# Taking all dummy matrix products out of an attention and mixture-of-experts layer

## The chip, the cores and the metric

The kernel runs on all 8 cores of one Trainium2 chip (two dies of four cores). Each core takes 2 of the 16 sequences and works alone; no data goes from core to core. The time of an execution is that of its slowest core. The metric is the median device time of several executions, in microseconds (us).

## The reference

The reference is one transformer layer with the normalisation behind each half. Input x is 16 sequences of 512 tokens with 128 channels.

```python
qkv = x @ Wqkv + bqkv                       # 16 heads of 8 channels
q, k = rope(q), rope(k)
scores = where(causal, q @ k.T * 8 ** -0.5, -inf)
x = layernorm(x + softmax(scores) @ v @ Wproj + bproj)
c = top 4 of 16 experts out of the 2 best of 4 groups, by softmax(x @ gate_w.T)
y = sum over experts e of c[e] * (silu(x @ w1[e]) * (x @ w3[e])) @ w2[e]
z = (silu(x @ ws1) * (x @ ws3)) @ ws2
x = layernorm(x + y + z)
```

None of the dummy products is part of this: they multiply a tile of zeros by itself and their result is never read.

## The kernel before

**Opening.** For each of its two sequences a core forms q, k and their copies with channels turned for the rotary embedding (names q, qr, k, kr), each as three products of split operands (lines 890 to 892, 128x512), and then v by four plain products (line 901; the trace has two matrix instructions for each). VectorE adds the bias and applies cosine and sine (line 1160), adds the two halves (L504), and forms the low part of the second sequence's input (`xtl`, L1136), for which TensorE waits before it opens the second sequence. VectorE, ScalarE and GpSimd split q and k into bf16 parts, and DMA queues of SyncE and ScalarE lay the parts out as rows of `qs` and `kz`.

**Attention.** The 16 heads are worked in 8 groups j = 0 to 7 of four heads. Scores are computed twice. `score_first` (L993) makes a score unit that VectorE reduces to row maxima over a causal mask (`reduce_first`, L1199); ten units make a group. The maxima are split on GpSimd (`split_max`, L694 to L700), turned by TensorE (item "m", L923), copied by ScalarE (L832) and laid by a DMA of SyncE into spare rows of `qs` (L621). `score_second` (L1018) then makes the transposed scores with the maximum already taken off, ScalarE takes the exponential (L856), GpSimd masks the diagonal (L682), and `weigh` (L1036) multiplies by v into the bank psO.

**Order.** TensorE's instructions are written out by slots: `for j in range(-MAX_AHEAD, NG)` with five slots u each. Slots with j of -2 and -1 hold first scores alone (the table `FIRST_ENDS` says how many units), slot (-1, 2) the item of group 0. From j = 0 on a slot has one `score_second` and, between one and three, first score units for later groups; `weigh(j - 1, u)` begins with j = 1. Score units of number 16 and above take turns in two banks (`FIRST_BANK`), so a unit waits until VectorE has reduced the one two places ahead of it.

**Dummy products.** `keep_warm(bank, n)` issues n products of the zero tile `noughts` (128x128 by 128x512, bf16; L954). Eight (`WARM[0]`) stand ahead of the opening products, four (`WARM[1]`) behind the opening, and one (`FILL`) in several places of the slots: in slots of j < 0 with u > 0 once, and once ahead of each further score unit, and in each slot of j = 0 once. That gives 15 in j < 0 and 5 in j = 0, 20 in all. They write psB while it is free and psO before the first `weigh` starts it afresh; nobody waits for them but the instructions behind them on TensorE. VectorE clears `noughts` first of all (L1130).

**After attention** come the projection, the norm, the router and the experts; no dummy product stands there.

Of the kernel before, what the change touches and what calls it, by code (L numbers as in the profile page):

```python
# [192 lines left out]
    return sum(not is_shared(k) and (k in WEIGHT_ON_VECTOR) == (m in WEIGHT_ON_VECTOR) for k in range(m))  # L193

WARM = (8, 4)
FILL = 1

HIDDEN_BANKS = 3
NARROW_FROM = 12  # L200
# [78 lines left out]
def layer_kernel(nc, x, xt_in, wqk_in, wv_in, bqkv, wproj, bproj, gwt_in, w1_in, w3_in, w2_in, consts, out):  # L279
    with ExitStack() as ctx:  # L280
# [606 lines left out]
        def _(pe):  # L887
# [63 lines left out]
            def keep_warm(bank, n):  # L951

                for _ in range(n):
                    nc.tensor.matmul(bank, noughts[:, 0:P], noughts[:, :], start=True, stop=True)  # L954

            pe.wait_ge(noughts_ready, 1)
            keep_warm(psB[1][:, 0:T], WARM[0])
            for b in range(B):
# [11 lines left out]
            pe.wait_ge(roped_ready[1], 1)  # L971
            keep_warm(psB[0][:, 0:T], WARM[1])
            pe.wait_ge(v_ready, B)
# [4 lines left out]
            def score_first(j, unit):  # L978

                g, b = j % G, j // G  # L980
                n = A_UNITS * j + unit
                if unit == 0 and g == 0:
                    pe.wait_ge(qk_loaded[b], QK_LOADS)
                if n == 0:

                    for side in range(2):
                        pe.wait_ge(rope_ready[side], 2 * B)
                if bank_read(n):

                    pe.wait_ge(a_reduced, bank_read(n))  # L990
                for h, qt, col in first_scores(unit):
                    width = P * (qt + 1)
                    last = nc.tensor.matmul(first_bank(n)[:, col:col + width],  # L993
                                            qs[b][half(h), g, h // 2, P * qt:P * qt + P], kz[b][half(h), g, h // 2, 0:width],
                                            start=True, stop=True)
                last.then_inc(a_scored, 1)
# [61 lines left out]
            for j in range(-MAX_AHEAD, NG):  # L1058
                for u in range(UNITS):
# [5 lines left out]
                    if j < 0 and u or j == 0:  # L1065
                        keep_warm(psO[:, :], FILL)
                    if u == UNITS - 1 and (j, u) in ITEM_AT_SLOT:
# [3 lines left out]
                    for n in units[1:]:  # L1071
                        if j < 0 and u:
                            keep_warm(psO[:, :], FILL)
                        score_first(*divmod(n, A_UNITS))
# [389 lines left out]
```

## Time and profile before

| | us |
|---|---|
| median of 3 executions | 173.89 (173.51 to 174.08) |
| the profiled execution | 170.21 |
| span of its slowest core, core 5 | 168.3 |
| fastest core of it, core 2 | 163.2 |
| TensorE busy on core 5 | 142.2 (84%) |
| VectorE busy on core 5 | 124.8 (74%) |

### The profile page before, as it was taken

How to read it: one execution, taken by the hardware profiler on the slowest of the kernel's cores; microseconds unless marked ns; L12 is line 12 of the kernel's file. 1: busy time of each engine (PE TensorE's matmuls, PEld its weight loads, DVE VectorE, ACT ScalarE, POOL GpSimd, SP SyncE). 2: the span in 40 equal slices, each digit the busy share in tenths (PEclk: the TensorE clock that was granted, in tenths of full speed). 3: DMA queues.
4: the chain of work that ended last, by engine and by line, in shares of the span. 5: the costliest groups of instructions: out<-in, count | busy, mean ns of one | idle time of the engine just before them, and what ended most of it. 6: DMA issues, size and time to landing. Idle time of an engine off the chain costs nothing.

```text
span 168.3 us, 2677 instructions; the slowest of 8 cores (163.2 to 168.3 us)
## 1 busy us (share of the span) xinstructions
PE 142.2 (84%) x840; PEld 66.3 (39%) x840; DVE 124.8 (74%) x466; ACT 76.9 (46%) x108; POOL 69.2 (41%) x134
## 2 busy tenths in 40 slices
PE   7678595999999979798999698699977999999910
PEld 2456121123132323133333244287645666555200
DVE  4489699987698999959999728239947966555482
ACT  2324200446278876639376977642247232122301
POOL 8633613653324497828735555005329300004200
PEclk9999999555599999879999999999999999999985
DMA  5937740243501541000000000049800000000012
GB/s 142 227 76 219 224 121 0 61 133 94 189 3 15 152 129 47 7 0 3 0 5 4 3 4 0 8 104 240 161 0 0 0 2 0 0 0 4 6 56 62
DMA packets 9686, 10.52 MB, mean 62 GB/s; under 512 B 1548, under 2 KB 7564, under 8 KB 9660
## 3 DMA queue, kind: packets, MB, share of 16 engines
q1 hardware_dynamic: 8520, 9.49, 21.7%
q10 hardware_dynamic: 1152, 0.85, 2.1%
q8 instruction: 7, 0.11, 0.3%
q14 instruction: 7, 0.06, 0.2%
HBM read 6.54 MB, written 0.56 MB: 42 GB/s over the span
## 4 chain that ended last, share of the span: by engine, by line
PE 50%; DVE 36%; issue 5%; ACT 3%; ACTq 2%; DMA 1%; POOL 1%; SPq 0%; DVEq 0%; POOLq 0%
DVE psA L1199 12%; PE psO L1092 8%; PE psA L993 7%; PE psO L1036 7%; PE psB L1018 4%; PE psM L896 3%; PE psB L890 3%; PE psB L892 3%; PE psB L891 2%; PE psM L901 2%; DVE psB L1199 2%; PE psA L890 2%; DVE mx L1199 2%; PE psB L1105 2%; PE psA L892 2%
## 5 line engine op out<-in xcount | busy, mean ns | idle before, releaser
L1199 DVE CUSTOM_DVE_ANT_0 psA<-psA,mask 128x384 f32<-128x384 f32 (+2 forms) x112 | 51.9, 520 | 8.2 <-PE psA L993 8.1
L856 ACT ACTIVATE probs<-psB 128x1024 f32<-128x1024 f32 x40 | 40.5, 1028 | 17.7 <-PE psB L1018 17.3
L682 POOL TENSOR_SCALAR_AFFINE_SELECT probs<-probs 128x256 f32<-128x256 f32 (+1 forms) x56 | 23.6, 439 | 24.8 <-ACT probs L856 24.8
L993 PE MATMUL psA<-kz,qs 64*128 64x384 bf16 (+2 forms) x112 | 28.4, 341 | 6.0 <-DVE mx L1199 3.9
L1036 PE MATMUL psO<-probs,v 128*9 128x512 f32 (+3 forms) x256 | 24.2, 459 | 0.0
L1018 PE MATMUL psB<-qs,kz 64*128 64x128 bf16 (+3 forms) x128 | 19.7, 333 | 0.4 <-DMA qs<-mrows 0.3
L993 PEld LDWEIGHTS psA<-kz,qs 64*128 64x128 bf16 x112 | 8.1, 98 | 29.1 <-DVE mx L1199 23.6
L1092 PE MATMUL psO<-scratch,w2s 128*128 128x512 f32 x34 | 17.4, 607 | 1.0 <-DVE scratch L596 1.0
L1199 DVE DVE_READ_ACCUMULATOR2_ANT mx<- 128x1 f32 x128 | 17.8, 139 | 0.0
L871 ACT ACTIVATE scratch<-psB 128x512 f32<-128x512 f32 x11 | 6.6, 600 | 14.9 <-PE psB L892 14.8
L557 POOL TENSOR_TENSOR small<-small 128x4 f32<-128x4 f32 x3 | 0.6, 199 | 20.4 <-DVE small L547 20.3
L1018 PEld LDWEIGHTS psB<-qs,kz 64*128 64x128 bf16 x128 | 5.9, 98 | 7.6 <-issue 4.2
L871 ACT ACTIVATE scratch<-psA 128x512 f32<-128x512 f32 x7 | 4.2, 598 | 9.9 <-PE psA L892 9.7
L954 PE MATMUL psO<-noughts 128*128 128x512 bf16 x20 | 8.5, 474 | 0.0
L1092 PEld LDWEIGHTS psO<-scratch,w2s 128*128 128x128 f32 x34 | 5.9, 188 | 5.3 <-DVE scratch L596 2.5
L832 ACT COPY mrows<-psM 48x128 bf16<-48x128 bf16 x8 | 2.1, 258 | 12.3 <-PE psM L923 12.2
L1199 DVE CUSTOM_DVE_ANT_0 psB<-psB,mask 128x512 f32<-128x512 f32 (+3 forms) x16 | 7.4, 528 | 0.0
L1036 PEld LDWEIGHTS psO<-probs,v 128*9 128x9 f32 x256 | 4.1, 89 | 7.9 <-issue 7.4
L890 PE MATMUL psB<-xh,w1h 128*128 128x512 f32 x11 | 6.8, 615 | 0.0
L694 POOL CAST mparts<-mx 128x16 bf16<-128x16 f32 x8 | 1.6, 195 | 11.7 <-DVE mx L1199 11.7
L896 PE MATMUL psM<-identf,ot 128*128 128x128 f32 x32 | 5.6, 302 | 0.9 <-ACT ot L795 0.9
L1397 DVE TENSOR_TENSOR qs<-scratch,psB 128x512 f32<-128x512 f32 x5 | 3.3, 686 | 3.2 <-PE psB L892 3.2
(175 smaller groups left out, 259.4 us busy)
## 6 DMA issues: line engine op xcount, KB each, us to landing
qs<-parts SPq DMA_DIRECT2D x12, 128.0 KB
probs<-bounce_c SPq DMA_DIRECT2D x2, 640.0 KB, 9.9
kz<-parts SPq DMA_DIRECT2D x9, 128.0 KB
scratch<-in_w SPq DMA_DIRECT2D x2, 576.0 KB, 5.8
w2s<-in_w SPq DMA_DIRECT2D x1, 576.0 KB, 4.5
xt<-in_xt SPq DMA_DIRECT2D x2, 256.0 KB, 5.3
xb<-in_x SPq DMA_DIRECT2D x2, 256.0 KB, 6.3
probs<-bounce_c SPq DMA_DIRECT2D x2, 256.0 KB, 5.6
```

The lines of the kernel that those rows point to most:

```text
L682: return nc.gpsimd.affine_select(out=ap, in_=ap, compare_op=ALU.is_ge, fill=0.0, base=0, pattern=[[0, heads], [1, P]], channel_multiplier=-1)
L856: nc.scalar.activation(probs[:, j % 2, u, :], psB[(UNITS * j + u) % 2][:, :], ACT.Exp, scale=SCALE).then_inc(exp_done, 1)
L871: nc.scalar.activation(s[n % S_BUFS], hidden_bank(n, 0), ACT.Silu).then_inc(silu_ready, 1)
L890: nc.tensor.matmul(dst, weights_h, right_h, start=start, stop=False)
L892: return nc.tensor.matmul(dst, weights_l, right_h, start=False, stop=stop)
L896: last = nc.tensor.transpose(bank[:, P * t:P * t + P], source[t], identf[:, :])
L954: nc.tensor.matmul(bank, noughts[:, 0:P], noughts[:, :], start=True, stop=True)
L993: last = nc.tensor.matmul(first_bank(n)[:, col:col + width], qs[b][half(h), g, h // 2, P * qt:P * qt + P], kz[b][half(h), g, h // 2, 0:width],
L1018: last = nc.tensor.matmul(psB[n % 2][:, col:col + T - P * kt], kz[b][half(h), g, h // 2, P * kt:P * kt + P], qs[b][half(h), g, h // 2, P * ...
L1036: last = nc.tensor.matmul(psO[32 * h:32 * h + VCOLS, P * kt:T], v[j // G][:, kt, HG * (j % G) + h, :], probs[:, j % 2, unit, at:at + T - P ...
L1092: nc.tensor.matmul(psO[:, :], w2s[:, at], hidden_values(m), start=first, stop=last).then_inc(y_added, 1)
L1199: last = nc.vector.tensor_tensor_reduce(out=scores_at, in0=scores_at, in1=mask[:, T - width:T], scale=1.0, scalar=MASKED, op0=ALU.add, op1 ...
```

## The change

Both constants are set to zero, so `keep_warm` issues nothing anywhere. The clearing of `noughts` and the wait of TensorE for it stay.

```diff
-WARM = (8, 4)
-FILL = 1
+WARM = (0, 0)
+FILL = 0
```

## Rows read from the trace of the kernel before

**Rows 1.** The page: busy totals, then tenths busy in 40 slices (PEclk: granted clock).
```profile
PE 142.2 (84%) x840; PEld 66.3 (39%) x840; DVE 124.8 (74%) x466; ACT 76.9 (46%) x108; POOL 69.2 (41%) x134
PE   7678595999999979798999698699977999999910
DVE  4489699987698999959999728239947966555482
PEclk9999999555599999879999999999999999999985
```
**Rows 2.** The view of all cores: span and mean granted clock.
```profile
core 0: 164.9 us, clock 0.945
...
core 5: 168.3 us, clock 0.923
core 6: 167.8 us, clock 0.922
core 7: 165.0 us, clock 0.956
```
**Rows 3.** Core 5, the tile noughts: minimum, median, maximum ns, first and last start.
```profile
L954 PE MATMUL psO<-noughts x20: 379/390/634, 20.5 to 40.8; 128*128 128x512 bf16 x20
...
L954 PE MATMUL psB<-noughts x12: 379/631/631, 1.2 to 17.8; 128*128 128x512 bf16 x12
```
**Rows 4.** Core 5, TensorE in order of time: start us, us, line, operation.
```profile
1.24 3.59 PE L954 MATMUL psB<-noughts 128*128 128x512 bf16 x8 [1.24 <-DVE noughts L1130]
6.28 0.77 PE L890 MATMUL psA<-xth,wqkh 128*128 128x512 f32 x1 [1.45 <-DVE wqkl L1141]
6.84 0.63 PE L891 MATMUL psA<-xtl,wqkh 128*128 128x512 f32 x1
7.27 0.63 PE L892 MATMUL psA<-xth,wqkl 128*128 128x512 f32 x1
...
9.28 0.40 PE L891 MATMUL psB<-xtl,wqkh 128*128 128x512 f32 x1
9.52 0.39 PE L892 MATMUL psB<-xth,wqkl 128*128 128x512 f32 x1
...
19.99 0.39 PE L993 MATMUL psA<-kz,qs 64*128 64x512 bf16 x2 [1.83 <-DVE v L1169]
...
52.16 1.05 PE L1036 MATMUL psO<-probs,v 128*9 128x512 f32 x8
```
**Rows 5.** Core 6, the same view.
```profile
6.28 0.47 PE L890 MATMUL psA<-xth,wqkh 128*128 128x512 f32 x1 [1.45 <-DVE wqkl L1141]
...
19.39 0.39 PE L993 MATMUL psA<-kz,qs 64*128 64x512 bf16 x2 [2.00 <-issue]
```
**Rows 6.** Core 0, the same view.
```profile
6.38 0.77 PE L890 MATMUL psA<-xth,wqkh 128*128 128x512 f32 x1 [1.55 <-DVE wqkl L1141]
...
20.34 0.40 PE L993 MATMUL psA<-kz,qs 64*128 64x512 bf16 x2 [2.04 <-issue]
...
43.29 1.05 PE L1036 MATMUL psO<-probs,v 128*9 128x512 f32 x8
...
50.93 1.05 PE L1036 MATMUL psO<-probs,v 128*9 128x512 f32 x8
```
**Rows 7.** Core 5 by stretches: busy us by engine, granted clock, DMA share, GB/s.
```profile
20.00:28.00 8.00, 7.19 (x34) 1.93 (x34) 7.48 (x33) 0.29 (x1) 1.29 (x2) 1.00 0.31 88
28.00:32.32 4.32, 3.10 (x10) 0.69 (x11) 4.32 (x19) 1.14 (x3) 3.07 (x6) 0.68 0.01 3
32.32:43.45 11.13, 11.03 (x44) 3.10 (x45) 9.61 (x43) 6.27 (x8) 4.87 (x12) 0.50 0.52 143
43.45:46.70 3.25, 2.86 (x15) 0.41 (x14) 1.76 (x9) 0.83 (x2) 1.19 (x5) 0.51 0.33 127
46.70:52.16 5.46, 5.12 (x50) 1.73 (x50) 4.97 (x21) 4.37 (x7) 1.95 (x6) 1.00 0.01 2
```
**Rows 8.** Core 5, the chain that ended last: start us, us, what.
```profile
30.43 1.84 DMA qs<-mrows
...
33.35 0.54 PE psO L954
...
40.87 0.54 PE psO L954
```

## The prediction

> **What bounds the kernel now.** I read the page's slices first, then the view of all cores, then TensorE in order of time, core by core, and last the chain of waits through the stretches that hold dummies. The slices show TensorE and VectorE both near full through attention, and a hole in the granted clock, four slices at half level, from about 30 us on [rows 1]. The cores end 3.4 us apart between core 0 and core 5, and the mean clock goes with it: 0.945 and 0.956 on cores 0 and 7, 0.923 and 0.922 on cores 5 and 6 [rows 2]. So what counts is the slowest core, and the slowest is the one that spent most time at the low level. 32 dummies stand in the trace, 12 into psB and 20 into psO [rows 3]. Three stages hold them.
>
> Opening, 1.2 to 20 us on core 5. Eight dummies run at the low level from 1.24 for 3.59 us, TensorE idles 1.45 us, and the first product starts at 6.28. What bounds here is a ping-pong between the products and VectorE's rotary work, then the layout of rows by DMA. First scores start at 19.99 [rows 4].
>
> Scores alone, 20 to 32.3 us. VectorE is busy 7.48 of 8.00 us and then 4.32 of 4.32 [rows 7]: it is the bound, and the way from the first maxima over a 1.84 us DMA [rows 8] sets when group 0 starts.
>
> Group 0, 32.32 to 43.45 us. TensorE is busy 11.03 of 11.13 us, at a clock of 0.50, VectorE 9.61 [rows 7]. Here TensorE is the bound, and dummies stand on the chain itself.
>
> **The change part by part.** I count on core 5 and on core 6, which lie 0.5 us apart; the slower of the two after the change is the new time.
>
> *The five dummies of group 0.* Four of the five stand on the chain with 0.54 us each (first and last in [rows 8]): 4 x 0.54 = 2.16 us of the chain goes. What is late next is VectorE: it idles only 11.13 - 9.61 = 1.52 us of this stage [rows 7]. So the gain is at most 1.5 us; it is less because a second score still keeps TensorE off the first scores that VectorE waits for, in each of five slots. I take 1.2 us. Bounds: 0.5 and 1.5 us if the clock is as low as before; were TensorE alone the bound, 2.2 us.
>
> *The 15 dummies of the stage ahead.* VectorE covers them [rows 7]. Without them a clock that falls early costs little: from 20 to 28 us TensorE's 7.19 us still had some ten dummies in them and lay under VectorE's 7.48 [rows 7], so first scores alone, at twice their length, should lie under it too. Cost 0; bounds -0.2 and +0.3 us (the latter one first score at the low level and a start that nothing hides). If the cover were gone, 15 x 0.32 to 0.54 us would be won, but it is not.
>
> *The four behind the opening.* TensorE waits in any case until 19.99 (idle 1.83 us behind them [rows 4]). Nothing is queued behind them that could start earlier. Cost 0, bounds 0 and +0.1.
>
> *The eight ahead of the opening.* They end ahead of the first product with 1.45 us to spare, so as work they cost nothing. The question is the clock. On core 5 the first products start 0.43 us apart (6.84, 7.27) and the last of the sequence 0.24 us apart (9.28, 9.52) [rows 4]: six products or so went by at the low level in spite of the dummies. On core 0 the first product also took 0.77 us; on core 6 it took 0.47, the high level [rows 5, 6]. From first product to first score: core 6 19.39 - 6.28 = 13.11 us with none at the low level; core 5 19.99 - 6.28 = 13.71 us with about six; core 0 20.34 - 6.38 = 13.96 us with about nine. That is 0.10 us for each low product, half the 0.2 us that it takes longer, since VectorE hides the rest. Without dummies I take all twelve at the low level on a core that was warm: 12 x 0.095 = 1.1 us. Core 5 loses 0, since its first half was low and its own products brought the level back; core 6 loses 1.1. Bounds for a core that was warm: 0 (DMA and VectorE hide it) and 12 x 0.2 = 2.4 us (nothing hidden).
>
> A sentence apart on the Trainium skill. Its page "TensorE: Matmul & The Clock Gate", section "Why this matters for your kernels", says to warm TensorE up with products before the work that counts and to leave no long idle gap between bursts; read plainly it speaks for the dummies in all three stages. The trace agrees on core 6's opening only: on cores 0 and 5 the dummies bought nothing, and in group 0 TensorE was busy 11.03 of 11.13 us and the level stayed at 0.50 [rows 4 to 7]. By the page the sum would lose the low level's cost everywhere; that is the second rival below.
>
> *The way back to full clock.* Core 5 got the high level back at 46.7, some 3.25 us into the products with v; the last dummy was by then 5 us past [rows 7, 8]. So it is the real work that brings it back, and that stays. Group 1 took 52.16 - 43.45 = 8.71 us on core 5 and 50.93 - 43.29 = 7.64 us on core 0, which had the high level throughout [rows 4, 6, 7]: 1.07 us for 3.25 us at the low level, 0.33 us each. Without dummies in group 0 TensorE comes less filled into the products with v, and I allow 1 us more at the low level: +0.3. Bounds 0 and +1.1 us (once more the same wait). Core 0 loses its early return, 1 to 1.5 us, but has 3.4 us in hand.
>
> *Sum.* Core 5: 168.3 - 1.2 + 0.3 = 167.4. Core 6: 167.8 + 1.1 - 1.2 + 0.3 = 168.0. The slowest core goes from 168.3 to 168.0 us, -0.3. Around the span lie 170.21 - 168.3 = 1.9 us, which do not change, so the profiled execution would take 169.9. The median of the runs is 3.7 us above that execution; I carry the difference over: 173.89 - 0.3 = 173.6 us.
>
> **The rivals.**
>
> *Forecast: the two cancel.* The dummies of group 0 give 1.2 us to every core, the missing warm-up takes 1.1 us from those which had it, and the slowest is now one of these. Own range: opening 0.8 to 1.4, group 0 0.9 to 1.5, way back 0 to 0.6, so -0.7 to +1.1 around core 6's 167.8, against the old 168.3: -1.2 to +0.6, of which I keep 173.1 to 174.3.
>
> *Slower: the level is lost and comes back late.* One mechanism: the dummies had kept TensorE nearer to what brings the high level back; without them it falls earlier on all cores and returns a step later in group 1. Place: 20 to 50 us. Price: 1.1 for the return as above, opening at the upper part of its bound, 1.5, against a gain of 1.0 in group 0 on core 6: 167.8 + 1.5 + 1.1 - 1.0 = 169.4, +1.1 on 168.3, so 175.0 us. For it: core 5 held the high level from 20 to 28 us with dummies in the stream [rows 7], and nothing shows that it would without. Against it: core 5 lost the level at 30 us with the dummies in place. It decides from the point where the return lies over 1.5 us later than before. The page named above would have it so, at about this price.
>
> *Faster: the slowest core never profited from them.* In this execution the slowest core had a low opening anyway. If the slowest core is mostly one of that kind, the loss of the opening falls on cores that have time in hand, and the 1.2 to 1.5 us of group 0 stay whole; with VectorE also starting its units earlier: -1.5, 172.4 us. For it: core 5, the slowest, gains 1.2 by itself. Against: core 6 is 0.5 us behind it and loses 1.1.
>
> *The change doesn't do what it says* can't be here: with zero counts no L954 instruction is issued.
>
> **How the numbers follow.** Forecast 0.36, slower 0.38 as a whole side, faster 0.26; within the slower side the mechanism above has 0.30, and 0.08 go to sizes of the opening near its upper bound. About 0.3% (0.5 us) is what a measurement of this kernel can tell from no change. The forecast's own range reaches past 0.5 us by a little on both sides, so of its 0.36 I leave 0.32 within 0.3%: faster 0.30, same 0.32, slower 0.38. No single case beats the forecast's 0.36. The range: low end 172.2 (the faster rival with a little more), high end 175.8 (the slower rival with the opening at 2.3 of its 2.4 bound: 0.8 more). The likeliest case alone: 173.1 to 174.3.
>
> **What would show it.** In the profile of the changed kernel: no row L954. Opening: on all cores the first products start 0.43 us apart, and from first product to first score it takes about 14.2 us; 13.1 on some core would prove the warm-up idle, over 15 would prove it dear. Scores alone: from the first L993 to the first L1018 12.3 us as now (32.32 - 19.99), with VectorE above 0.9 busy, whatever the clock. Group 0: from the first L1018 to the first L1036 about 9.9 us instead of 11.13, VectorE idle under 0.5 us. Group 1: 8.7 to 9.0 us, on all cores alike, cores 0 and 7 too. The cores should lie closer together than now. I am wrong if group 0 doesn't shorten, if the high level is not back by 50 us, or if it is lost again behind 50 us on more cores than before, for which I have counted nothing.

## The result, and the profile after

The ratio of the changed kernel to the kernel before is 1.020, 95% interval 1.015 to 1.024: slower, by some 2%. The medians of twelve executions each say far less: 173.75 us (171.34 to 174.18) after 173.60 (169.73 to 174.28), 0.1%. The two don't measure the same thing. The kernel before took 169.7 to 170.5 us four times and 172.8 to 174.3 eight times, a lower and an upper mode; the changed one took 171.3 once and 172.9 to 174.2 eleven times. The ratios here and below leave out executions in which a die ran at a lower clock than the other, and those over 1.5% above the fastest of their kernel, so by that rule this ratio sets eight executions of the changed kernel (171.3 to 173.9 us) against only the four of the lower mode before. So 1.020 is the distance from the lower mode before to the upper mode after, while the median of the kernel before lay in the upper mode already. The means of all twelve are 172.6 and 173.5 us, 0.5% apart. The upper mode was there before; the change makes it nearly certain.

The page of the changed kernel, slowest core (core 0): busy totals, then tenths in 40 slices.

```profile
PE 138.6 (81%) x808; PEld 64.8 (38%) x808; DVE 124.9 (73%) x466; ACT 77.1 (45%) x108; POOL 69.2 (40%) x134
...
PE   0578385698998979899889879779977999999910
...
DVE  4489599989647699977999826446965984564482
...
PEclk9999855555555899969999999999999999999995
```

The 32 dummies are gone (808 matrix products after 840), VectorE's work is the same, and the hole in the granted clock is twice as wide as in [rows 1]: eight slices instead of four. The view of all cores of the same execution:

```profile
core 0: 171.8 us, clock 0.866
core 1: 167.1 us, clock 0.905
core 2: 166.2 us, clock 0.913
core 3: 167.4 us, clock 0.901
core 4: 165.1 us, clock 0.916
core 5: 170.7 us, clock 0.867
core 6: 167.0 us, clock 0.904
core 7: 171.6 us, clock 0.865
```

Three cores stand apart from five. The five lie at 165.1 to 167.4 us, under the slowest of [rows 2]; the three, all at a mean clock of 0.865 to 0.867, lie at 170.7 to 171.8 us, and the longest of them makes the time. Over the twelve executions 30 of 96 cores had a mean clock of 0.881 or less, and eleven executions held at least one.

Core 0 by stretches (scores alone in two pieces, group 0, group 1 in two pieces, group 2): length, busy us of TensorE, its weight loads, VectorE, ScalarE, GpSimd, granted clock, DMA share, GB/s.

```profile
20.00:28.00 8.00, 6.65 (x22) 1.56 (x22) 6.92 (x31) 0.38 (x1) 1.16 (x1) 0.50 0.33 93
28.00:32.90 4.90, 2.21 (x9) 0.49 (x7) 4.90 (x21) 1.16 (x3) 3.20 (x6) 0.50 0.01 3
32.90:42.70 9.80, 8.89 (x39) 2.90 (x39) 9.36 (x43) 5.96 (x8) 4.87 (x12) 0.50 0.55 167
42.70:46.00 3.30, 2.88 (x16) 0.42 (x15) 1.81 (x9) 1.16 (x2) 1.19 (x5) 0.50 0.27 110
46.00:54.60 8.60, 8.06 (x49) 2.07 (x49) 5.23 (x21) 5.26 (x7) 2.57 (x6) 0.50 0.17 45
54.60:65.30 10.70, 9.59 (x73) 2.97 (x72) 9.18 (x43) 7.20 (x10) 5.05 (x11) 0.86 0.22 55
```

And core 4, one of the five, in the same view:

```profile
32.90:42.70 9.80, 8.90 (x43) 2.90 (x47) 9.36 (x42) 5.97 (x8) 4.88 (x12) 0.50 0.50 137
42.70:46.00 3.30, 2.80 (x16) 0.43 (x15) 1.81 (x9) 1.25 (x2) 1.19 (x5) 0.62 0.55 199
46.00:54.60 8.60, 8.29 (x77) 2.79 (x77) 7.87 (x33) 6.64 (x9) 3.64 (x11) 1.00 0.27 72
```

Compare with [rows 7]. Group 0 is 9.8 us long instead of 11.13, with VectorE now the bound (9.36 of 9.80). Both cores enter the products with v (L1036) at 42.7 us and at the low level. Core 4 has the high level from 45.2 us. Core 0 does the same work at the low level through the whole of group 1 and into group 2; the clock rises at 57.5 us. Group 1 costs it 12.0 us (42.71 to 54.68) where core 5 of the kernel before took 8.71 [rows 4, 7]; TensorE is the bound, with VectorE busy 5.23 of 8.60 us. A core like this, which gets the high level back only at 53 us or later, is called late below.

The opening of core 0, TensorE in order of time:

```profile
6.28 0.76 PE L890 MATMUL psA<-xth,wqkh 128*128 128x512 f32 x1 [6.28 <-DVE wqkl L1141]
6.84 0.63 PE L891 MATMUL psA<-xtl,wqkh 128*128 128x512 f32 x1
7.27 0.63 PE L892 MATMUL psA<-xth,wqkl 128*128 128x512 f32 x1
...
9.78 0.39 PE L892 MATMUL psB<-xth,wqkl 128*128 128x512 f32 x1
...
20.34 0.61 PE L993 MATMUL psA<-kz,qs 64*128 64x512 bf16 x2 [2.92 <-issue]
```

The first products run at the low level (0.43 us apart), as on core 0 of [rows 6] in spite of its dummies; the ninth, at 9.78 us, has the high level. First scores start at 20.34 us on both.

### The profile page after: what moved, and what is told of

Its sections match the earlier page's. It is cut to its first block, busy times and chain, and to the rows that moved or that the text cites. A ratio compares the mean times of both kernels' runs of the same rounds, so it can differ in the third digit from the quotient of the medians.

```text
span 171.8 us, 2613 instructions; the slowest of 8 cores (165.1 to 171.8 us)
## 1 busy us (share of the span) xinstructions
PE 138.6 (81%) x808; PEld 64.8 (38%) x808; DVE 124.9 (73%) x466; ACT 77.1 (45%) x108; POOL 69.2 (40%) x134
## 4 chain that ended last, share of the span: by engine, by line
PE 48%; DVE 41%; issue 5%; ACT 3%; ACTq 1%; DVEq 0%
DVE psA L1199 15%; PE psO L1092 8%; PE psO L1036 8%; PE psA L993 7%; DVE psB L1199 4%; PE psB L1018 4%; PE psM L896 3%; DVE mx L1199 3%; PE psM L901 2%; PE psA L890 2%; PE psB L892 2%; PE psB L890 2%; PE psB L891 2%; PE psB L1105 2%; PE psA L892 2%
## 5 line engine op out<-in xcount | busy, mean ns | idle before, releaser
L993 PE MATMUL psA<-kz,qs 64*128 64x384 bf16 (+3 forms) x112 | 31.2, 376 | 8.5 <-DVE mx L1199 5.2
L1036 PE MATMUL psO<-probs,v 128*9 128x512 f32 (+3 forms) x256 | 26.0, 490 | 0.0
L1018 PE MATMUL psB<-qs,kz 64*128 64x384 bf16 (+3 forms) x128 | 21.3, 353 | 1.3 <-DMA qs<-mrows 1.3
L1018 PEld LDWEIGHTS psB<-qs,kz 64*128 64x128 bf16 x128 | 6.5, 102 | 8.7 <-issue 3.8
L890 PE MATMUL psA<-xth,wqkh 128*128 128x512 f32 x4 | 2.3, 573 | 8.0 <-DVE wqkl L1141 6.3
L1036 PEld LDWEIGHTS psO<-probs,v 128*9 128x9 f32 x256 | 4.1, 89 | 9.1 <-issue 8.5
```

The lines of the kernel that those rows point to most:

```text
L890: nc.tensor.matmul(dst, weights_h, right_h, start=start, stop=False)
L993: last = nc.tensor.matmul(first_bank(n)[:, col:col + width], qs[b][half(h), g, h // 2, P * qt:P * qt + P], kz[b][half(h), g, h // 2, 0:width],
L1018: last = nc.tensor.matmul(psB[n % 2][:, col:col + T - P * kt], kz[b][half(h), g, h // 2, P * kt:P * kt + P], qs[b][half(h), g, h // 2, P * ...
L1036: last = nc.tensor.matmul(psO[32 * h:32 * h + VCOLS, P * kt:T], v[j // G][:, kt, HG * (j % G) + h, :], probs[:, j % 2, unit, at:at + T - P ...
```

## The experiments

The dummies were put back in parts. The opening has 8 + 4 of them, the stretch of scores alone (ahead of group 0) 15, group 0 five. Theory A: those of group 0 make the level come back early; without them a core may miss it at the first products with v and stay low into group 2. Rivals: those ahead of group 0 do it (B), or those of the opening (C). In every kernel of this section but e7 and e9 `FILL` is split in two constants (for e1, e2, e3, e8 and e10 only the constants are shown further down, written in one line):

```diff
-                    if j < 0 and u or j == 0:
-                        keep_warm(psO[:, :], FILL)
+                    if j < 0 and u:
+                        keep_warm(psO[:, :], FILL_AHEAD)
+                    if j == 0:
+                        keep_warm(psO[:, :], FILL_GROUP0)
```

**Only group 0** (e1):

```diff
-WARM = (8, 4)
-FILL = 1
+WARM, FILL_AHEAD, FILL_GROUP0 = (0, 0), 0, 1
```

> Only the five dummies of group 0 stand; the eight and four of the opening and the 15 ahead of group 0 are out. Theory A (the dummies of group 0 bring the full clock back early, or ready it to come back at the first products with v, on those cores that would otherwise miss it there and stay low until 57 us): few cores with a mean clock of 0.86 to 0.88, one in ten or fewer against 30 of 96 in the changed kernel; group 0 about 11.1 us again on cores that are low; the median near that of the kernel before, within 0.5%, and the lower mode (170 to 171 us) in about half of the executions. Rival B (the dummies ahead of group 0 do it, by holding the level until 28 us): late return on about three cores of ten as in the changed kernel, and 173.8 us or more, since group 0 is 1.3 us longer besides. Rival C (the opening does it): the same as B.

**Only ahead of group 0** (e2):

```diff
+WARM, FILL_AHEAD, FILL_GROUP0 = (0, 0), 1, 0
```

> Only the 15 dummies ahead of group 0 stand. Theory A: the share of cores with the late return stays near 30 in 96, median 173.5 to 174, as in the changed kernel. Rival B: one core in ten or fewer returns late, and with group 0 at 9.8 us this is the fastest of the three, about 169 to 170 us. Rival C: as A.

**Only the opening** (e3):

```diff
+WARM, FILL_AHEAD, FILL_GROUP0 = (8, 4), 0, 0
```

> Only the eight and the four dummies of the opening stand. Theory A: the first scores start up to 1.1 us earlier on the cores that the eight warm up, the late return stays at about 3 cores in ten, the median is 173 to 174. Rival C (the opening decides): late return on one core in ten or fewer, about 169 us.

Measured: in nearly all timed executions of these three, and of the kernel before beside them, some cores show a third level, a granted clock of 0.81 (cores 2 to 5 of e1's profile from 18 us on), and take 176 us or more. They set the medians, 182.8 (e1), 182.6 (e2) and 182.7 (e3) beside 183.2 us of the kernel before, so the medians that were expected could not be tested. Cores at that level are left out of every count below. The others can be read core by core. In e1's profile, with group 0's dummies, none of the four that are left returned late, and core 0 had the level back ahead of the first product with v (43.1 us). Core 0 of e1, two pieces of group 0 and then group 1:

```profile
32.80:40.60 7.80, 7.28 (x32) 2.26 (x34) 6.79 (x29) 4.37 (x6) 3.48 (x9) 0.50 0.40 116
40.60:43.10 2.50, 2.02 (x18) 0.69 (x16) 2.50 (x15) 1.73 (x3) 1.41 (x3) 1.00 1.02 369
43.10:50.70 7.60, 6.88 (x64) 2.13 (x63) 6.86 (x27) 5.26 (x8) 3.14 (x10) 1.00 0.12 32
```

With the opening's dummies alone, core 5 of e3, group 0, group 1 and group 2:

```profile
31.84:41.60 9.76, 8.89 (x39) 2.91 (x39) 9.32 (x42) 5.90 (x8) 4.87 (x12) 0.50 0.55 178
41.60:53.60 12.00, 11.05 (x66) 2.50 (x66) 7.15 (x29) 6.52 (x8) 3.76 (x11) 0.50 0.11 27
53.60:64.30 10.70, 9.59 (x73) 2.96 (x72) 9.18 (x43) 7.20 (x10) 5.13 (x11) 0.87 0.36 89
```

It is core 0 of the changed kernel over again, 12.0 us for group 1, although its opening was warmed and its first scores came at 19.44 us. Two of the six cores that are left were late. Rival C falls. For e2 one core of eight was late (53.6 us) and none returned inside group 0; as B would have one or fewer late, e2's profile does not decide between A and B. The late one, core 3, in group 1:

```profile
43.13:54.88 11.75, 10.65 (x65) 2.48 (x64) 6.89 (x29) 6.27 (x8) 3.70 (x11) 0.55 0.14 39
```

**The kernel before again** (e7, no edit) and **two dummies in each slot of group 0, none elsewhere** (e8, the edit below):

```diff
+WARM, FILL_AHEAD, FILL_GROUP0 = (0, 0), 0, 2
```

> The kernel before unchanged, for eight more cores in a profile. Theory A: some cores get the level back inside group 0 (39 to 42 us), the others at 44 to 47; at most one of eight as late as 53 to 58. Rivals (the late return is chance, whatever the dummies): about two or three of eight late.

> Only group 0 has dummies, two in each slot. Theory A: nearly all cores get the level back inside group 0, by 42 us, none after 47. Group 0 costs up to 10 x 0.54 us where the level is low all through, 13 us and more, less where it returns. Rival B (dummies only shift the moment by making group 0 longer): the level returns at 45 to 47 us or at 57, as with none.

Measured: e7, seven cores lost the level at 28 to 30 us, one of them got it back at 40.6, six at 45.4 to 47.1, none later; the eighth was low from 21 to 28 us and held the high level from then on. e8, all eight got it back between 36.4 and 43.3 us, each ahead of its first product with v. Core 3 of e8, group 0 and group 1:

```profile
32.66:42.90 10.24, 9.79 (x50) 2.99 (x50) 9.15 (x43) 6.21 (x8) 4.87 (x12) 0.78 0.51 156
42.90:50.50 7.60, 6.88 (x64) 2.14 (x63) 6.86 (x28) 5.17 (x8) 3.12 (x10) 1.00 0.16 60
```

So more of group 0's dummies bring more cores back early, as A says, and the ten dummies cost less than was expected, 9.9 to 12.0 us for group 0, because the level returns while they run. e8's one execution took 170.37 us, e7's 170.44.

**The changed kernel again** (e9, no edit) and **the kernel before without the opening's dummies** (e10, the edit below):

```diff
+WARM, FILL_AHEAD, FILL_GROUP0 = (0, 0), 1, 1
```

> The changed kernel unchanged, no dummy anywhere. Theory A: a third of the cores get the full level back only at 53 to 58 us, so nearly every execution holds one and takes 172.9 to 174.2 us; none comes back inside group 0. The kernel before swings between 169.5 to 170.6 and 173.5 to 174.6, so the ratio of medians is between 1.00 and 1.02 as the draws fall. If the late return were chance and not the dummies, both kernels would show the two modes equally often.

> The kernel before without the eight and the four dummies of the opening; the 20 others stand. Theory A: all cores run the opening products at the low level and start the first scores 14.0 to 14.6 us after the first product, against 12.9 to 14.0 before; late return as in the kernel before. The slowest core loses 0 to 0.7 us, since in the kernel before the slowest was often one that the eight had not warmed: median within 0.5% of before. Rival (the opening is most of the loss): 1 us or more slower, 0.6% and up.

Measured: e9 174.14 us median of 6 beside 174.09 of 11 for the kernel before, whose executions lay between 168.9 and 184.2; no ratio could be given. In its profile three cores of eight returned at 53.5 to 57.8 us, none inside group 0. Core 6 of e9, group 1:

```profile
42.80:54.70 11.90, 10.95 (x64) 2.47 (x63) 7.05 (x29) 6.42 (x8) 3.76 (x11) 0.50 0.23 68
```

e10: 174.24 us median of 7, no ratio either. First product to first score took 13.7 to 14.5 us on all cores, near the 14.0 to 14.6 expected. Four cores returned inside group 0 (41.1 to 42.1), but two returned only at 54.5 and 59.5, where none of e7 and none of the first profile of the kernel before had: the expectation of a late return as in the kernel before is not borne out by this one profile. So with all 20 dummies of the slots in place a late return is still possible.

The profiles together (those with further dummies follow below), cores counted by when the high level came back after its fall ahead of group 1:

```
dummies in group 0          cores   inside group 0   44 to 47 us   53 us or later
none: changed, e2, e3, e9     30          0               21              9
one a slot: before, e1,
   e7, e10                    28         10               14              2
two a slot: e8                 8          8                0              0
(two further cores, of e7 and e10, held the level from 28 and 30 us on
 and stand with the 28, in no column)
```

9 of 30 against 2 of 28 late, and 0 of 30 against 10 of 28 inside group 0. For the early return that is clear. For the late one it is not: e2, in the first row, has the dummies ahead of group 0 and gives only one of its nine.

**The same question asked of every execution.** The span and mean clock of each core are known for every execution beside the experiments, not only for the profiled ones. In the profiles of the kernels listed here every core with a span of 169.8 us or more was a late one, and 9 of 11 late ones had such a span (169.3 and 169.4 the other two). Counted so:

```
kernel                                     cores   169.8 us or more
changed (the twelve, and e9)                140        45
only the opening's dummies (e3)              40        11
only group 0's (e1)                          38         5
only those ahead of group 0 (e2)             32         1
both, without the opening's (e10)            46         7
before (41 executions, all 32 dummies)      284        25
```

So those ahead of group 0 alone make the late return rarer (1 of 32 against 45 of 140), and so, with less certainty, do group 0's alone (5 of 38); the opening's alone do not (11 of 40). e10's 7 of 46 beside 25 of 284 are too few to tell whether the opening's add anything. A as it stood, group 0's dummies and not those ahead, is not borne out: it had the share of e2 near 30 in 96, and B's sign for e2, one in ten or fewer, came. B alone is not borne out either, since it had about three in ten for e1. What A has right is the early return.

The same count explains the two modes of the kernel before. Of its 41 executions 25 have no core at the third level (nor at 648 us, as two cores of one had): the 11 with such a core took 172.4 to 176.4 us, the 14 without 168.9 to 170.7. Of the changed kernel's 17, the 15 with one took 172.7 to 174.2, the two without 170.5 and 171.3. A late core is what parts the modes in both kernels. The change raises its share from 9% to 32% of the cores, and so from about half of the executions to nearly all.

**Which cores are late.** In the profiles of the changed kernel, e9 (the same again) and e3, whose slots have no dummies, the level fell for the last time ahead of group 1 at 19.5 to 22.8 us, after whatever it did in the opening. Take the time from this fall to the first product with v. On the 14 cores that came back at 45 to 47 us it was 20.5 to 21.6 us; on the eight late ones it was 19.0 to 19.8 us (three) or 22.4 to 22.8 us (five). No core lies on the wrong side. In all profiles above, a core that came back inside group 1 in time did so 1.8 to 3.5 us behind its first product with v. So on these cores, which had no dummies in the slots, the late return isn't chance: it goes with how the changes of a core's level fall against its work. That dummies act by shifting the two is my reading. It comes from the finished traces, and no run tested it.

**Holding the level instead of winning it back.** In the kernel before the level fell at 28.1 to 31.0 us on seven of eight cores, from the place on where TensorE waits 1.6 us for the turn of the first maxima. Five kernels put dummies there. e4: six ahead of that turn, three ahead of the first second score, one a slot in group 0. e5: the same with two a slot. e6: e5 and two more at the head of groups 1 to 4. e11: e5 with three instead of six. e12: e5 without the opening's twelve.

```diff
+                    if (j, u) == (0, 0):
+                        keep_warm(psO[:, :], BEFORE_SECOND)   # 3
...
+                    if ITEM_AT_SLOT.get((j, u)) == ("m", 0):
+                        keep_warm(psO[:, :], BEFORE_TURN)     # 6, in e11 3
```

> The kernel before, with six more dummies ahead of the turn of the first maxima (where TensorE idles 1.6 us at 27 to 29 us) and three ahead of the first second score. If the low level in group 0 comes from that idle stretch (theory A's first half), the clock stays at 1.00 past 30 us on most cores, group 0 takes about 10 us and group 1 7.6 us, and spans fall to 162 to 165 us, median 167 to 169. If group 0's own work can't hold the level, it falls some microseconds later, as on core 1 of the kernel before (34.7 us), and the gain is under 1 us, or the nine dummies cost up to 1 us.

> As the held kernel (dummies of before, six more ahead of the turn of the first maxima, three ahead of the first second score), with two dummies instead of one in each slot of group 0. In the held kernel five of eight cores lost the level again at 34 to 38 us, inside group 0, or kept it there and lost it at 58. Theory A: two dummies a slot hold it there, as VectorE bounds group 0 at the full clock and TensorE has 1.3 us to spare: seven or eight cores stay at 1.00 from 25 us to group 1, group 0 takes 8.9 to 9.1 us, spans 162 to 166 us. Rival (it is the data or the engine's idle places elsewhere, not the dummies' number): as many cores fall as in the held kernel, and those take 2 us longer for the doubled dummies.

> As the one above, with two dummies more at the head of groups 1 to 4 (in the first slot, once ScalarE has copied the bank), to hold the level at 58 and at 69 us, where 2 and 5 of 8 cores lost it. If that works no core falls there and the slowest is at 164 us or under (1.4 us less than with the fall); cost of the eight dummies at the full clock 8 x 0.22 = 1.7 us less what VectorE hides, so within 1 us of the one above if no core would have fallen.

> As the kernel with nine more dummies and two a slot in group 0, but three instead of six ahead of the turn of the first maxima. There, three of eight cores were at the low level at that place, ran the six at 0.43 us each and started group 0 1.3 us late, and those were the slowest. With three, that start is on time on all cores (12.3 to 12.5 us after the first scores), the slowest core is about 1 us earlier, 167 us; if three do not hold the level through 27 to 29 us on the others, these fall and come back at 36 to 42, and the gain is gone.

> The kernel with nine more dummies and two a slot in group 0, without the twelve of the opening. The first scores start up to 1.4 us later on cores that the eight warm up; the level in group 0 is held as there. Median 0 to 1.2 us above that kernel's, 168 to 169.3 us.

Measured. e4: four cores held it through group 1 (two of them to the end of the work), the other four fell at 36 to 37 us inside group 0, and one of these came back as late as 57.9, so one dummy a slot does not hold the level there; of its times no ratio could be given (median 180.1 us, again with cores at the third level). e5: 168.04 us median of 6 (167.02 to 168.73) beside 172.39 of the kernel before; ratio 0.989, interval 0.982 to 0.995. No core was low in group 0. All six lie under the fastest of the 17 executions of the kernel before beside it (169.0 us), whose upper mode the ratio leaves out. This is the one kernel here that is shown to be faster than the kernel before; it did not run beside the changed one, whose fastest execution took 170.5 us. e6: ratio 1.006, 1.003 to 1.009, slower, so e5 was better without the eight: they did not stop the falls (three cores at 60 us, two of them again at 70) and cost 0.5 us in each of groups 0 to 3 (9.68 us for group 0 where e5 took 9.15, 8.18 for group 1 where it took 7.64). e11: ratio 0.993, interval 0.977 to 1.009; e12: 0.998, 0.984 to 1.013, both undecided. e12's median of six was 169.7 us (169.0 to 183.6), above the 168 to 169.3 expected; in its profile four cores started group 0 13.9 to 15.1 us after the first scores, and none was low in group 0. In e11's profile group 0 started 12.3 us after the first scores on all cores, where in e5 three cores started 1.6 us late (13.9 us). On one of these, core 1, the six dummies ran from 28.98 to 30.38 us, past the time when the maxima were ready (28.90). They ran at the high level, which was back at 27.8 us, and not at 0.43 us each as was thought for e11; the core had been low from 21.0 us until then, and its work ahead of the six was behind. In e11 no core was low between 20 and 28 us, so its profile does not show that three dummies cure such a late start. It does show that three are enough to hold the level at 27 to 29 us, on all eight cores; that they are faster in time isn't shown. Core 0 of e11, scores alone, group 0, group 1:

```profile
20.00:28.00 8.00, 7.56 (x36) 2.06 (x34) 7.85 (x35) 0.00 (x0) 1.39 (x3) 1.00 0.27 78
28.00:31.95 3.95, 2.64 (x13) 0.86 (x15) 3.95 (x19) 1.14 (x3) 2.79 (x4) 1.00 0.03 7
31.95:41.10 9.15, 8.35 (x50) 2.69 (x50) 8.98 (x43) 6.19 (x8) 4.87 (x12) 1.00 0.52 156
41.10:48.70 7.60, 6.89 (x64) 2.14 (x63) 6.87 (x28) 5.23 (x8) 3.13 (x10) 1.00 0.20 78
```

Even with ten dummies in group 0 that stage is shorter than the 9.80 us of the changed kernel, which has none: at the high level VectorE covers them.

## Why the prediction was wrong, step by step

*Five dummies of group 0, -1.2 us.* Right. From the first L1018 to the first L1036 it took 9.8 us on all eight cores (9.9 predicted), 1.3 us less than the 11.13 of [rows 7], and VectorE's idle time fell to 0.44 us.

*Fifteen dummies ahead, 0.* Right as the price of that stage, 12.4 to 12.6 us for 12.3, with every core at the low level from 19.5 to 22.7 us on. But their effect further on was put at nothing: by the counts above they keep cores from being late.

*Opening, +1.1 us on cores that had been warm.* Right within its bounds: 13.7 to 14.5 us from first product to first score on all cores, 14.2 predicted; on core 6, for which the 1.1 stood, it was 1.4 us more. On the slowest core it cost nothing, because cores with a low opening were there before.

*The way back to full clock, +0.3 us, bounds 0 and +1.1.* This step failed. On five cores it held, group 1 taking 8.7 us. On cores 0, 5 and 7 group 1 took 12.0 us and group 2 10.7, against 8.71 on core 5 before and 9.5 in group 2 (61.67 less 52.16 us there): 3.3 + 1.2 = 4.5 us more, four times the upper bound. I had taken "the real work brings it back" from cores that returned 2 to 3 us into group 1, all cores then in the low level doing so, and set the bound at one more such wait. But the cores that did not show the case were cores 0, 2 and 7, which had returned inside group 0, at 39 to 41 us. Core 0 before, group 0 in two pieces:

```profile
32.72:41.10 8.38, 7.86 (x34) 2.40 (x35) 7.27 (x32) 4.91 (x7) 3.68 (x10) 0.50 0.35 97
41.10:43.29 2.19, 1.71 (x12) 0.54 (x10) 2.01 (x11) 1.24 (x2) 1.19 (x3) 1.00 0.71 202
```

Without dummies some such core goes on into group 1 at the low level, and no row of the kernel before could show what happens to it then. That it is these cores, and not any, that miss the return in group 1 is my reading. The experiments show the counts: 0 of 30 cores returned inside group 0 without its dummies, and 9 returned at 53 us or later. I even counted core 0's loss as "1 to 1.5 us" and harmless.

*The slowest of eight.* The sum was made for cores 5 and 6, the slowest before. With a chance of about 30 in 96 for each core, the slowest of eight is a late one in 95 of 100 executions (an estimate, 1 - 0.69^8, if the cores are independent), as measured in 11 of 12. In the profile the slowest core is now core 0, which in the profile before had the second shortest span (164.9 us). Without its three late cores that execution's slowest would have been at 167.4 us, where the sum had 168.0.

*From the span to the median.* The prediction had seen that the median lay 3.7 us above the profiled execution and carried this over as if it were fixed. It is no fixed amount: it is a late core, which the profiled execution before did not have and most others did. So the profiled execution of the changed kernel took 173.85 us and not the 169.9 of the sum, and still the median of twelve, 173.75, stands beside the 173.6 that were forecast. That agreement is luck: the missed cost of the late core and the late core already in the median of the kernel before cancel.

*What I counted as nothing.* The level fell again for 3.4 us near 70 to 75 us on six of eight cores, where it had on two. It costs about 1.4 us (group 4, counted like the others from its first product with v to that of the next, takes 9.3 us instead of 7.9). The change did not touch that place; it moved when each core comes to it. Whether the share of such cores really rose isn't shown: e7, the kernel before, had five of eight.

The second rival was the nearest: its mechanism (the level lost earlier on all cores, back later in group 1) and its side were right, its price of 1.1 us too low for the same reason. The ratio of 1.020 on the 170.2 us of the lower mode is 3.4 us; in profiles, 171.8 less 168.3 is 3.5, which is 4.5 + 1.4 for the late core, less 1.3 for group 0, and less the 1.4 that core 5 of the kernel before had already paid at 70 us, with 0.3 us for start and rounding.

The Trainium skill, page "TensorE: Matmul & The Clock Gate", section "Why this matters for your kernels", asks for TensorE to be kept busy and for no long idle gap between bursts. The held kernels go that way: filling the idle place of 1.6 us at 27 to 29 us kept the level on every core of e11. The changed kernel does not agree with a plain reading: TensorE was busy 8.06 of 8.60 us in group 1 of core 0, and the level stayed low.

*Open.* Why the level comes back in group 1 or not, given the times of fall and first product above, isn't settled, nor why these times part the cores; instructions and data sizes are the same on all cores. How much of the rarer late return is due to each part of the dummies isn't either: 5 of 38 and 1 of 32 are too few to tell e1 from e2. The late core as the reason of the upper mode before rests on spans and mean clocks of each execution and on e10's two late cores; no upper execution of the kernel before itself has a profile.

## What to carry to other kernels

Before dummy products are taken out or put in, list for every core when the granted clock falls and when it comes back, and ask of the cores that come back early what would happen to them without the dummies: they, not the slowest ones, may be the next bound. With eight cores that finish together, a case that one core in three has sets the time of nearly every execution, and one that a core in eleven has sets half of them, so the price of a step is its price on the worst core, weighed by the chance that one of eight has it. Where the executions of a kernel fall into two modes, look at the modes and how often each comes: a median can sit in one of them and hide a change of their shares, and a ratio of one mode to the other overstates it. And the cheap place for dummies was where TensorE waits anyway just ahead of a dense stage, at the high level, and not inside a stage that already ran low, where each cost 0.54 us instead of some 0.24 (six in 1.47 us on a core of e5).

## What the hardware showed that was not expected

A core can stay at the low level for 37 us (20.0 to 57.5, core 0 after) while TensorE is 87 to 95% busy from 32.9 us on. Cores with identical programs part into groups, back at 45 to 47 us or at 53 to 60 us, with nothing between in any profile, and in the kernels without slot dummies the time from the fall to the first product with v tells them apart without exception (14 cores and 8). The dummies, whose operands are all zeros, do count for the clock: with two a slot in group 0 all eight cores returned by 43.3 us, with none not one of 30 had.
